# Two layer norms and the joint between two graph layers: rows normed early, statistics and norm read from PSUM

### What does this kernel compute?

```python
def L0(x, adj, W, b, a):                      # attention, 4 heads of 32
    h = (x @ W + b).reshape(Bb, Nn, H, D)
    e = einsum('bnhd,d->bnh', h, a_i)[:, :, None, :] + einsum('bnhd,d->bnh', h, a_j)[:, None, :, :]
    e = where(e > 0, e, 0.2 * e)
    e = where(adj[..., None] > 0, e, NEG)
    return einsum('bijh,bjhd->bihd', softmax(e, axis=2), h)

def L1(x, A_init, W1, ..., Wt, bt):           # adjacency from |x_i - x_j|
    D = abs(x[:, :, None, :] - x[:, None, :, :])
    h = leaky(norm_over_all_pairs(einsum('bijc,oc->bijo', D, W1) + b1) * g1 + be1)
    A = softmax(where(A_init > 0, h @ W2.T + b2, NEG), axis=-1)
    y = (A @ x) @ Wg.T + bg
    y = leaky(norm_over_all_rows(y) * gg + beg)
    return concatenate([x, y], axis=2) @ Wt.T + bt

x = _layernorm(x + L0(x, adj, ...), axis=-1)
x = _layernorm(x + L1(x, adj, ...), axis=-1)
```

### What does the change do?

1. Start. W0 is loaded ahead of the other weights and turned by itself; the other three weights are loaded from SP's queue and are transposed and copied after graph 0's scores. Wt's half for x has the identity added to it, so that the residual comes out of the same matmul.
2. Joint. The moments of tiles 0 to 59 are taken when the third graph from the end is done; groups 0 to 4 are normed on VectorE before the last graph's rows are added, and groups 0 to 2 are transposed and groups 0 and 1 copied between the last two graphs' own steps. The last four tiles have moments and a square root of their own.
3. Second pass. bt is no longer added on VectorE. It enters PSUM by a matmul of 32 rows (a matrix whose first row of each block of 32 is one, by bt), which opens each bank.
4. End. A group of four tiles has one bank of eight. The x part and bt of groups 0 to 7 are multiplied ahead of y's norm. Statistics are read from PSUM, and so is the norm: all four tiles of 6 groups on VectorE and of 10 groups on ScalarE, in batches of 4, 4, 4, 2 and 2 groups. A bank is free when its group is normed. Each group's store waits for one engine.

The em and pt buffers of stage 1 move by 6144 and 2048 elements in the ring, to leave room for the first groups.

```diff
@@ -65,6 +65,8 @@
...
     WIN = PAIRS + RECTS - 1
+    BATCHES = ((0, 4), (4, 8), (8, 12), (12, 14), (14, 16))
+    BY_DVE = (2, 3, 7, 11, 13, 15)
     LAST = B * PAIRS + 25
     assert N == 2 * P and C == P and 2 * O == P and CHUNKS == 16 and HC == 2 * BANK
...
@@ -159,6 +162,10 @@
         denr = ps[1][:, 768:768 + NT * H]
         ptp = ps[2]
+        lnp = [banks[:, i * BANK:(i + 1) * BANK] for i in (0, 1, 6, 7)]
+        obank = [banks[:, i * BANK:(i + 1) * BANK] for i in range(8)]
         dps = banks[:, 0:CH]
         hps = [ps[2], ps[3]]
...
@@ -340,10 +359,17 @@
...
-            load_l0(0, 0)
+            sp.dma_start(xi[0], x[0, :, :].rearrange("(t p) c -> p t c", p=P)).then_inc(xi_loaded[0], 16)
+            sp.dma_start(acols[:, 1:2], bass.AP(a0.tensor, a0.offset + DH, [[0, H], [1, DH], [1, 1]])).then_inc(a_loaded, 16)
+            sp.dma_start(adjt[:, 0, :].rearrange("p (t n) -> p t n", t=NT),
+                         adj[0, :, :].rearrange("(t p) n -> p t n", p=P)).then_inc(adj_loaded[0], 16)
             load_l0(1, 1)
-            sp.wait_ge(w_loaded, 64)
-            sp.wait_ge(a_loaded, 48)
+            sp.dma_start(wraw[0:O, 0, :], W1).then_inc(w_loaded, 16)
+            sp.dma_start(wraw[:, 1, :], Wg).then_inc(w_loaded, 16)
+            sp.dma_start(wraw[:, 2:4, :], Wt.rearrange("o (k c) -> o k c", k=2)).then_inc(w_loaded, 16)
+            sp.wait_ge(w0_loaded, 16)
+            sp.wait_ge(a_loaded, 32)
+            sp.wait_ge(b0_loaded, 16)
...
@@ -524,14 +552,9 @@
...
-            for k in range(2):
-                act.dma_start(acols[:, k:k + 1],
-                              bass.AP(a0.tensor, a0.offset + k * DH, [[0, H], [1, DH], [1, 1]])).then_inc(a_loaded, 16)
-            act.dma_start(b0col, b0.rearrange("(n a) -> n a", a=1)).then_inc(a_loaded, 16)
-            act.dma_start(w0raw, W0).then_inc(w_loaded, 16)
-            act.dma_start(wraw[0:O, 0, :], W1).then_inc(w_loaded, 16)
-            act.dma_start(wraw[:, 1, :], Wg).then_inc(w_loaded, 16)
-            act.dma_start(wraw[:, 2:4, :], Wt.rearrange("o (k c) -> o k c", k=2)).then_inc(w_loaded, 16)
+            act.dma_start(acols[:, 0:1], bass.AP(a0.tensor, a0.offset, [[0, H], [1, DH], [1, 1]])).then_inc(a_loaded, 16)
+            act.dma_start(w0raw, W0).then_inc(w0_loaded, 16)
+            act.dma_start(b0col, b0.rearrange("(n a) -> n a", a=1)).then_inc(b0_loaded, 16)
             act.dma_start(b0b, b0.rearrange("(a n) -> a n", a=1).to_broadcast([P, C])).then_inc(b0b_loaded, 16)
...
@@ -569,6 +592,18 @@
...
+            def row_deviations(k):
+                act.wait_ge(ln_var, k + 1)
+                part = slice(60, 64) if k else slice(0, 60)
+                nc.scalar.activation(rstd[:, part], rstd[:, part], ACT.Sqrt).then_inc(ln_sqrt, 1)
...
@@ -579,25 +614,25 @@
                     exponentials_of(b, 0)
                 if 0 <= b + 1 < B:
                     bend_scores(b + 1)
+                if b == B - 1:
+                    row_deviations(0)
+                if b == B:
+                    to_ring(1)
                 if 0 <= b - 1 < B:
                     copy_sums(b - 1)
                 if 0 <= b + 2 < B:
                     transposed_x(b + 2, b % 2)
                 if 0 <= b < B:
                     copy_weights(b, 0)
-            act.wait_ge(ln_var, 1)
-            nc.scalar.activation(rstd[:, :], rstd[:, :], ACT.Sqrt).then_inc(ln_sqrt, 1)
-            def to_ring(g, q):
-                act.wait_ge(ln_tr, g + 1)
-                src = ps[q][:, 0:BANK].rearrange("p (h n) -> p h n", h=4)
-                nc.scalar.activation(ring_ap(g * 2 * RING, [[WRAP, 4], [1, HALF]]), src, ACT.Copy)
-                nc.scalar.activation(ring_ap(g * 2 * RING + HALF, [[WRAP, 4], [1, QUART]]), src[:, :, 0:QUART],
-                                     ACT.Copy).then_inc(ln_copied, 1)
-            for g in range(TILES // 4):
-                to_ring(g, g % 4)
+                if b == B - 1:
+                    to_ring(0)
+            for g in range(2, TILES // 4 - 1):
+                to_ring(g)
+                if g == 5:
+                    row_deviations(1)
+            to_ring(TILES // 4 - 1)
...
@@ -730,45 +765,49 @@
             def deviations(k):
                 act.wait_ge(o_var, k + 1)
...
+                part = slice(4 * BATCHES[k][0], 4 * BATCHES[k][1])
+                nc.scalar.activation(rstd[:, part], rstd[:, part], ACT.Sqrt).then_inc(o_sqrt, 1)
             def norm_out(g):
-                for t in (1, 2, 3):
-                    tile = rows[:, 4 * g + t, :]
-                    last = nc.scalar.activation(tile, tile, ACT.Identity, scale=bass.AP(rstd, g * 4 + t, [[TILES, P], [1, 1]]),
+                for t in range(4):
+                    last = nc.scalar.activation(rows[:, 4 * g + t, :], obank[g % 8][:, t * C:(t + 1) * C], ACT.Identity,
+                                                scale=bass.AP(rstd, g * 4 + t, [[TILES, P], [1, 1]]),
                                                 bias=bass.AP(row_stat, (g * 4 + t) * 6, [[TILES * 6, P], [1, 1]]))
                 last.then_inc(on_ready_act, 1)
             for g in range(8):
                 norm_y(g)
-            for k in range(4):
+            for k, (lo, hi) in enumerate(BATCHES):
                 deviations(k)
                 if k < 2:
                     for g in range(4 * k + 8, 4 * k + 12):
                         norm_y(g)
                 act.wait_ge(o_rstd, 2 * k + 2)
-                for g in range(4 * k, 4 * k + 4):
-                    norm_out(g)
+                for g in range(lo, hi):
+                    if g not in BY_DVE:
+                        norm_out(g)
...
         @block.tensor
...
-            pe.wait_ge(w_loaded, 64)
-            tw = ps[0]
-            nc.tensor.transpose(tw[:, 0:P], w0raw, ident[:, :])
-            nc.tensor.transpose(tw[:, P:P + O], wraw[0:O, 0, :], ident[0:O, 0:O])
-            nc.tensor.transpose(tw[:, 2 * P:3 * P], wraw[:, 1, :], ident[:, :])
-            nc.tensor.transpose(tw[:, 3 * P:4 * P], wraw[:, 2, :], ident[:, :])
-            nc.tensor.transpose(tw[:, 4 * P:5 * P], wraw[:, 3, :], ident[:, :]).then_inc(wt_ready, 1)
+            pe.wait_ge(w0_loaded, 16)
+            nc.tensor.transpose(ps[0][:, 0:P], w0raw, ident[:, :]).then_inc(w0_turned, 1)
             pe.wait_ge(w_copied, 1)
             pe.wait_ge(ablk_ready, 1)
-            nc.tensor.matmul(ps[1][:, 0:P], w0tr, wide_a, start=True, stop=True)
-            nc.tensor.matmul(ps[1][:, 512:513], wide_a, b0col, start=True, stop=True).then_inc(v_ready, 1)
-            pe.wait_ge(v_copied, 1)
+            nc.tensor.matmul(ps[3][:, 0:P], w0tr, wide_a, start=True, stop=True)
+            pe.wait_ge(b0_loaded, 16)
+            nc.tensor.matmul(ps[3][:, 512:513], wide_a, b0col, start=True, stop=True).then_inc(v_ready, 1)
+            def turn_weights():
+                pe.wait_ge(w_loaded, 48)
+                tw = ps[2]
+                nc.tensor.transpose(tw[:, P:P + O], wraw[0:O, 0, :], ident[0:O, 0:O])
+                nc.tensor.transpose(tw[:, 2 * P:3 * P], wraw[:, 1, :], ident[:, :])
+                nc.tensor.transpose(tw[:, 4 * P:5 * P], wraw[:, 2, :], ident[:, :])
+                nc.tensor.transpose(tw[:, 5 * P:6 * P], wraw[:, 3, :], ident[:, :]).then_inc(wt_ready, 1)
...
@@ -782,6 +821,8 @@
...
+                if b == 0:
+                    pe.wait_ge(v_copied, 1)
                 for t in range(NT):
...
@@ -802,6 +843,8 @@
...
+                else:
+                    pe.wait_ge(w_kept, 1)
                 for jt in range(NT):
...
@@ -836,8 +879,16 @@
...
+            def transpose_rows(g):
+                pe.wait_ge(ln_row, g + 1)
+                if g >= 4:
+                    pe.wait_ge(ln_copied, g - 3)
+                for t in range(4):
+                    last = nc.tensor.transpose(lnp[g % 4][:, t * P:(t + 1) * P], rows[:, 4 * g + t, :], ident[:, :])
+                last.then_inc(ln_tr, 1)
...
@@ -847,22 +898,23 @@
...
+                if b == B:
+                    transpose_rows(2)
                 if 0 <= b - 1 < B:
                     sums_to_rows(b - 1)
                 if 0 <= b + 2 < B:
                     project_x(b + 2)
-            def transpose_rows(g, q):
-                pe.wait_ge(ln_row, g + 1)
-                if g >= 4:
-                    pe.wait_ge(ln_copied, g - 3)
-                for t in range(4):
-                    last = nc.tensor.transpose(ps[q][:, t * P:(t + 1) * P], rows[:, 4 * g + t, :], ident[:, :])
-                last.then_inc(ln_tr, 1)
-            for g in range(TILES // 4):
-                transpose_rows(g, g % 4)
+                if b == -1:
+                    turn_weights()
+                if b == B - 1:
+                    transpose_rows(0)
+                if b == B - 1:
+                    transpose_weights(b, 1)
+                    transpose_rows(1)
+            for g in range(3, TILES // 4):
+                transpose_rows(g)
...
@@ -993,6 +1045,30 @@
...
```

(237 more changed lines are left out.)

25 lines of the change are left out of this document (5 added, 20 removed).

### Where does the old version spend its time?

How to read it: one execution, slowest core, us unless ns; L and a number is a source line. 1 busy time by engine, 2 the same in 40 slices (tenths; PEclk the granted TensorE clock), 3 DMA queues, 4 the chain that set the end, 5 groups by cost and what they waited for, 6 DMA issues and landing times.

```text
span 2208.7 us, 35341 instructions
## 1 busy us (share of the span) xinstructions
PE 1988.5 (90%) x13059; PEld 802.6 (36%) x13059; DVE 2086.9 (94%) x2519; ACT 2073.0 (94%) x2764; POOL 52.3 (2%) x50
## 2 busy tenths in 40 slices
PE   6888879999999999999999999996999999999976
PEld 4666633333333333333333333332222222222225
DVE  6999889999999999999999999998899999999976
ACT  4999869999999999999999999996999999999976
POOL 0000000000000000000000000000001000000000
PEclk9999989999999999999999999998999999999997
DMA  4111144444454444444444444444999999999962
GB/s 129 52 52 51 38 141 191 186 184 186 184 190 184 181 185 184 189 187 189 187 184 191 186 185 186 184 179 192 382 368 367 353 367 359 364 365 364 358 241 77
DMA packets 221281, 470.52 MB, mean 213 GB/s; under 512 B 52344, under 2 KB 143288, under 8 KB 196536
## 3 DMA queue, kind: packets, MB, share of 16 engines
q1 hardware_dynamic: 220048, 467.91, 57.0%
q10 hardware_dynamic: 1064, 0.36, 0.1%
HBM read 254.25 MB, written 213.91 MB: 212 GB/s over the span
## 4 chain that ended last, share of the span: by engine, by line
ACT 50%; DVE 25%; issue 8%; PE 3%; DMA 1%; SPq 0%; POOLq 0%; POOL 0%; DVEq 0%; ACTq 0%
ACT yt L639 15%; DVE diff L1343 11%; ACT diff L614 10%; ACT habs L626 7%; ACT hcopy L626 7%; ACT banks L630 6%; DVE diff L1348 5%; ACT diff L616 2%; PE banks L872 1%; DVE adjt L1360 1%; ACT habs L666 1%; DVE small L1373 1%; DVE prob L1384 1%; DVE rows L1188 1%; DVE adjt L1371 1%
## 5 line engine op out<-in xcount | busy, mean ns | idle before, releaser
L872 PE MATMUL banks<-diff,w1t 128*64 128x512 f32 x5136 | 1213.4, 602 | 90.4 <-ACT habs L626 38.4
L1203 DVE TENSOR_TENSOR diff<-ring 128x2048 f32<-128x2048 f32 x352 | 799.3, 2286 | 17.3 <-PE banks L872 17.3
L872 PEld LDWEIGHTS banks<-diff,w1t 128*64 128x64 f32 x5136 | 369.2, 137 | 812.0 <-issue 729.1
L1217 DVE TENSOR_SCALAR diff<-diff 128x2048 int32<-128x2048 int32 x354 | 418.1, 1219 | 0.0
L614 ACT ACTIVATE diff<-banks 128x2048 f32<-128x2048 f32 x128 | 318.9, 2491 | 2.8 <-PE banks L887 2.8
L626 ACT ACTIVATE hcopy<-banks 128x1024 f32<-128x1024 f32 x192 | 313.5, 1633 | 0.6 <-PE banks L872 0.6
L626 ACT ACTIVATE habs<-banks 128x1024 f32<-128x1024 f32 x192 | 313.6, 1634 | 0.1
L1343 DVE TENSOR_TENSOR diff<-ring 128x2048 f32<-128x2048 f32 x128 | 294.2, 2299 | 3.5 <-PE banks L872 3.5
L639 ACT ACTIVATE yt<-hcopy,par 128x2048 f32<-128x2048 f32 x96 | 251.3, 2618 | 0.0
L639 ACT ACTIVATE yt<-habs,par 128x2048 f32<-128x2048 f32 x96 | 250.8, 2612 | 0.0
L630 ACT ACTIVATE banks<-banks,par 128x1024 f32<-128x1024 f32 x128 | 219.9, 1718 | 5.4 <-PE banks L872 5.4
(11 more groups left out here) (213 smaller groups left out, 2229.8 us busy)
## 6 DMA issues: line engine op xcount, KB each, us to landing
kept<-hcopy SPq DMA_DIRECT2D x192, 512.0 KB, 2.7
kept<-habs SPq DMA_DIRECT2D x192, 512.0 KB, 2.7
hcopy<-kept SPq DMA_DIRECT2D x78, 1024.0 KB, 7.0
diff<-kept SPq DMA_DIRECT2D x76, 1024.0 KB, 7.3
habs<-kept SPq DMA_DIRECT2D x38, 1024.0 KB, 7.1
yt<-xrows SPq DMA_DIRECT2D x512, 40.0 KB, 2.0
adjt<-in_adj_dram SPq DMA_DIRECT2D x32, 256.0 KB, 2.9
diff<-in_x_dram SPq DMA_DIRECT2D x32, 128.0 KB, 2.1
```

The lines of the kernel that those rows point to most:

```text
L872: last = nc.tensor.matmul(dst[half * O:(half + 1) * O, bank * BANK:(bank + 1) * BANK], w1t[:, :], src[:, m * BANK:(m + 1) * BANK], start=T ...
L1203: v.tensor_tensor(shaped(diff[:, c % ND, :]), xj, xi_, ALU.subtract).then_inc(sub_done, 1)
L1217: v.tensor_scalar(bits, bits, ABS_BITS, None, ALU.bitwise_and).then_inc(abs_dve, 1)
```

### How long did it take before?

| | us |
|---|---|
| median of 3 runs (2207.18 to 2210.46) | 2209.41 |
| profiled execution, its own time | 2210.62 |
| its span | 2208.7 |
| VectorE busy | 2086.9 (94%) |
| ScalarE busy | 2073.0 (94%) |
| TensorE busy | 1988.5 (90%) |
| ScalarE's Prelu over stored chunks in the second pass (L666, three groups of the page) | 164.1 + 159.9 + 155.1 |
| chain of waits, shares | ACT 50%, DVE 25%, issue 8%, PE 3%, DMA 1% |

### What was predicted before the run?

The prediction took the two long passes as bound by ScalarE and VectorE together and nearly unchanged; start -4, joint -4, end -10 and second pass -1 us sum to -19 us, giving 2190 us, range 2181 to 2198.

### What happened to the run time?

New time over old: 0.9919, so faster.

| | before, us | changed, us |
|---|---|---|
| median (lowest to highest) | 2208.41 (2207.18 to 2210.46, 4 runs) | 2190.52 (2188.45 to 2194.40, 4 runs) |
| profiled execution, its span | 2208.7 | 2190.4 |

The ratio is 0.9919, 95% interval 0.9905 to 0.9932. Measured a second time, the same two kernels gave 2209.54 and 2192.96 us, ratio 0.9925 (0.9911 to 0.9939).

The account below looks back on a forecast made before the run.

Parts of the forecast that it names:

- Start: Beginning of the kernel: with W0 first, VectorE's first step of graph 0 about 5 us earlier, about 1 us returned; net -4 us.
- Joint: After the last graph's rows: early norms 5.2 us, square root about 1 us, rows delayed about 1.5 us; net -4 us.
- Second pass: Second long pass: 32 additions of bt leave VectorE, said to be off ScalarE's path; -1 us.
- End: First norm of y to last norm of rows: VectorE 26 us, ScalarE 28 us, 5 us added for banks; 33 instead of 43, -10 us.
- second moments: At the joint: the separate moments of the last tiles, said to stay on the path; no size of their own given.
- The way to the other side: Slower case, 2216 us: table loads and early transposes at the joint, engines waiting in turn at the end; chance of slower 0.03.

### Why was the prediction right in its total and wrong in its parts?

The forecast was 2190 us, the time was 2190.5 us. The total was right by luck, by errors that cancel; of four terms only the joint was near.

The main cause of the outcome: VectorE had less to do at two places where the other engines wait for it, and these two of the four places carry most of the gain. Two profiles of the changed kernel were set against the one of the kernel before. The joint gave 6.7 and 6.8 us (7.3 us less the 0.6 or 0.5 us by which the last rows came later). The second pass, where 32 additions left VectorE, was shorter by 11.2 and 6.3 us, of which about 5 to 7 us are the additions and the rest is the landings of loads in that execution. The end gave 2.3 and 3.6 us. The start took 2.1 us in the first profile and gave 1.1 us in the second. The first profile's parts are 6.7 + 11.2 + 2.3 + 0.2 - 2.1 = 18.3 us, the difference of the two spans; the second profile's add up to 17.7 us.

- **Start: forecast -4 us, measured +2.1 us in one profile and -1.1 us in the other; wrong.** The step that failed: that an earlier graph 0 moves stage 1. Graph 0 did start 1.9 and 4.35 us earlier (5 us were forecast), but the loads of graph 2 sit in SP's queue behind four loads of rows and thirteen of parameters. SP issued graph 2's x at 30.23 us before and at 31.89 and 28.98 us after, and TensorE waited 8.76 and 8.39 us for it, against 6.12 us before. The first graphs only wait longer at that point. With graph 2's loads issued ahead of the parameters that graph's first step came 5.0 us earlier, and so did the last graph's; the time went from 2192.96 to 2188.61 us, with overlapping intervals. The Trainium skill, DMA: Bandwidth & Descriptors, section Rules for kernel authors, says that spreading DMAs over the issuing engines does not help bandwidth and only saves sequencer issue time; the trace shows that this time can be what counts: 11 us of SP's issuing from bt to graph 2's x. Five further profiles of kernels with the same start also have the last graph's first step 0.5 to 1.1 us earlier than the kernel before has it; the first profile is the exception, with one early issue on SP of 2.33 us in place of 0.54 us.
- **Joint: forecast -4 us, measured -6.7 us; the mechanism right, the size low.** Five groups normed in VectorE's waits took 5.1 us off, as said (16.51 us of norms became 10.27 + 1.13 us). The moments and the square root gave 1.4 us instead of 1, since only four tiles' moments are left. The early transposes and copies delayed the last rows by 0.6 us, not 1.5. The rest, 0.8 us, came behind the last group and was not in the forecast: TensorE's first differences took 1.19 us at a granted clock of 1.00 instead of 2.03 us at 0.54. (The forecast's own terms, 5.2 + 1 - 1.5, make 4.7 us; it took off another 0.7 us for second moments without a working.) With the joint alone put back, rows to first chunk took 23.4 us instead of 16.2 us.
- **Second pass: forecast -1 us, profiled -11.2 and -6.3 us; wrong.** The step that failed: that the additions of bt lie off ScalarE's path, although the same forecast calls the passes bound by ScalarE and VectorE together. The pass has three limits within 0.4 us of one another: ScalarE's own work, 18.48 us a graph; VectorE's, 18.87 us with the additions; and the loads, with the DMA engines 98 to 99% busy. With loads halved, the additions alone made 2181.4 us into 2188.7 us, 6.5 us of it in the pass, and ScalarE, which idled 0.0 us of 470 us without them, idled 5.1 us with them. With full loads they made 2193.0 us into 2198.4 us (on two chips, on which the kernel before took 2209.5 and 2209.6 us). The Trainium skill, Perfetto Trace Analysis, section Identifying the Most-Contended Engine, calls the engine with the highest occupancy the one to work on first; here the measurement decides against it: with halved loads and the additions ScalarE had 464.9 us of 470 and VectorE 460.4 us, and it was VectorE's work that set the time. The loads are a limit of their own: halving them took the changed kernel from 2193.0 to 2181.4 us, and the same program's second pass took 547.2 us in one profile and 552.1 us in the other.
- **End: forecast -10 us, measured -2.3 and -3.6 us; wrong.** The step that failed: the sum took VectorE's 26 us and ScalarE's 28 us and added 5 us for banks; it left TensorE out. The two engines came near their forecast, 27.4 and 26.7 us busy. But with the norm in PSUM instead of the addition in SBUF, each bank is held until its rows are normed. So bt and x of groups 8 to 15 can't be multiplied ahead: TensorE idled 4.3 us for the first banks and then worked 20.5 us without a gap, all on the chain, the first 5.8 us of them at a granted clock of 0.50 (1.2 GHz). Before, all x parts ran beside VectorE's work. Leaving out these groups' bt and x matmuls took the end from 43.3 to 36.2 us and the time from 2193.0 to 2186.8 us (on two chips). Part of TensorE's wait is ScalarE's order: it norms y of four groups, 2.8 us, ahead of the first two groups' rows. No run changed that order, or the low clock, by itself, so their shares stay open.
- **The way to the other side** was named as table loads and order at the joint, and engines waiting in turn at the end. At the joint it did not show: the traces before and after both have four table loads in all, and the last rows came only 0.6 us later. At the end it did, in part: most of the gain there was lost, but nothing beyond it.

The range held the time, but not by the argument.

### What carries over to other kernels?

When several engines and the DMA engines are each full to within 2 or 3%, the busy share doesn't tell which binds, and neither does idle time that is mostly seams between instructions: VectorE showed some 10 us of it in 470 us both when it bound and when ScalarE did. What told them apart was ScalarE's idle time, 0.0 against 5.1 us, and above all taking work off one engine, or putting it back, and timing it. Two profiles of one kernel can differ by more than the effect looked for, so take several before a part is priced. An earlier start is worth little (here 1 of 4 us) until the next load in the same issuing queue comes earlier too: follow the queue's order up to the first wait that ends last. Moving a step so that a buffer is freed later (here the PSUM bank) moves the limit to whoever fills the buffer; sum that engine's work behind the first release, at the clock it will have after its wait.

### What did the runs show of the hardware that was not expected?

- The same program's second pass took 547.2 and 552.1 us in two profiles; the time of ScalarE's waits for 1 MB loads moved from 2.2 to 10.2 us in the two largest groups, at 98 to 99% busy DMA engines and 365 to 370 GB/s. With half the bytes per load (65 to 66% busy) the runs of a kernel lay within 1.0 and 1.8 us; at full loads within 2 to 14 us.
- Statistics read from PSUM took 0.89 us for four tiles at the end, 0.78 us from SBUF (3.11 us for 16), and VectorE's norm of four tiles 1.27 us from PSUM against 1.01 us from SBUF. ScalarE's norm was faster from PSUM: 4.30 us for 12 tiles against 4.71 us in the timelines.
